# Two buffers for a rotating row of scales, a reordered panel of weight preparation, and a reordered start in a fused attention and quantized FFN kernel

**Profile.** How to read it: one execution, slowest core, us unless ns; L and a number is a source line. 1 busy time by engine, 2 the same in 40 slices (tenths; PEclk the granted TensorE clock), 3 DMA queues, 4 the chain that set the end, 5 groups by cost and what they waited for, 6 DMA issues and landing times.

```text
span 644.6 us, 9715 instructions; the slowest of 8 cores (639.0 to 644.6 us)
## 1 busy us (share of the span) xinstructions
PE 607.9 (94%) x3392; PEld 300.9 (47%) x3392; DVE 408.6 (63%) x685; ACT 262.8 (41%) x491; POOL 34.2 (5%) x68
## 2 busy tenths in 40 slices
PE   6598999999999999999999899999999999999992
PEld 6355444444444444444444455555555444444442
DVE  4674977776677777773100345788887654888566
ACT  3573222233332222223010266676877412654331
POOL 0100000001011000002110000000000000000000
PEclk8798999999999999999999999999999999999997
DMA  8996999999999999972999593376433595062314
GB/s 261 266 195 208 192 191 175 181 190 196 196 200 187 211 226 174 177 140 55 150 172 170 97 171 100 100 206 152 94 98 78 177 261 147 31 202 95 98 66 130
DMA packets 54113, 103.46 MB, mean 161 GB/s; under 512 B 35633, under 2 KB 35633, under 8 KB 50225
## 3 DMA queue, kind: packets, MB, share of 16 engines
q0 software_dynamic: 9216, 33.56, 35.3%
q1 hardware_dynamic: 42674, 60.90, 33.3%
q10 hardware_dynamic: 2176, 8.39, 4.6%
HBM read 111.21 MB, written 16.79 MB: 199 GB/s over the span
## 4 chain that ended last, share of the span: by engine, by line
PE 52%; DVE 21%; issue 9%; ACT 9%; DMA 7%; DVEq 1%; SPq 0%; ACTq 0%; POOLq 0%
PE pF L935 17%; PE pF L912 17%; PE pF L830 11%; ACT wkz L383 8%; DVE kM L567 6%; DVE wkf L605 5%; DMA wqb<-wqkv 5%; DMA xbuf<-x_att 2%; PE pF L848 2%; DVE kSm L591 1%; DVE kSm L577 1%; PE pF L869 1%; DVE kRow L599 1%; PE pF L893 1%; PE pH L879 1%
## 5 line engine op out<-in xcount | busy, mean ns | idle before, releaser
L830 PE MATMUL pF<-aT,wqb 128*128 128x512 bf16 x1504 | 329.7, 379 | 6.9 <-DVE kT L539 3.5
L830 PEld LDWEIGHTS pF<-aT,wqb 128*128 128x128 bf16 x1504 | 145.2, 98 | 184.8 <-issue 14.8
L383 ACT ACTIVATE wkz<-wkf 128x2048 f32<-128x2048 f32 x16 | 58.8, 3673 | 156.1 <-DVE wkf L605 156.1
L912 PE MATMUL pF<-wpq,qT 128*128 128x512 bf16 x512 | 119.6, 379 | 0.0
L935 PE MATMUL pF<-kq,xqT 128*128 128x512 bf16 x496 | 107.2, 379 | 1.2 <-DVE xr L638 1.2
L935 PEld LDWEIGHTS pF<-kq,xqT 128*128 128x128 bf16 x496 | 48.5, 98 | 59.9 <-issue 1.6
L912 PEld LDWEIGHTS pF<-wpq,qT 128*128 128x128 bf16 x512 | 47.7, 98 | 47.2
L611 DVE SCALAR_TENSOR_TENSOR kqr<-wkz,kRow 128x2048 bf16<-128x2048 f32 x16 | 36.7, 2291 | 41.6 <-ACT wkz L383 41.6
L393 ACT ACTIVATE Ebuf<-pF,cols 128x128 bf16<-128x128 f32 x128 | 45.4, 368 | 24.6 <-DVE cols L619 24.5
L683 DVE SCALAR_TENSOR_TENSOR tt<-pF,cols,bqb 128x512 f32<-128x512 f32 x31 | 23.2, 749 | 32.9 <-PE pF L935 32.9
L539 DVE CAST vT<-pF 128x512 bf16<-128x512 f32 x16 | 10.9, 687 | 51.0 <-PE pF L830 51.0
(11 more groups left out here) (79 smaller groups left out, 495.8 us busy)
## 6 DMA issues: line engine op xcount, KB each, us to landing
wqb<-wqkv POOLq DMA_DIRECT2D x48, 512.0 KB, 11.3
wkf<-wk SPq DMA_DIRECT2D x16, 1024.0 KB, 9.0
xbuf<-x_att SPq DMA_DIRECT2D x8, 1024.0 KB, 16.8
kq_spill<-kqr SPq DMA_DIRECT2D x16, 512.0 KB, 10.9
wpq<-wp POOLq DMA_DIRECT2D x16, 512.0 KB, 14.7
xr<-x_res ACTq DMA_DIRECT2D x8, 1024.0 KB, 6.7
kq<-kq_spill SPq DMA_DIRECT2D x4, 2048.0 KB, 11.0
out<-xr SPq DMA_DIRECT2D x7, 1024.0 KB, 4.9
```

Of the source, the lines that this page charges most:

```text
L383: inc(s.activation(wkz.rearrange("p (c n) -> p c n", c=NC), wkf[ft % 2].rearrange("p (n c) -> p c n", c=NC), AF.Copy, bias=MAGIC), "kZ")
L830: mm = tn.matmul(pF[QBANK[j]][:, :], wqb[e % NW][:, 128 * c:128 * (c + 1)], aT[:, 8192 * h + 512 * c: 8192 * h + 512 * (c + 1)], start=(c ...
L912: mm = tn.matmul(pF[SLOTB[f % 3]][:, :], sT[:, 2048 * b + 128 * m: 2048 * b + 128 * (m + 1)], wpq[u][:, 512 * m:512 * (m + 1)], start=(m = ...
```

**Old kernel.**

- time, median of 3 runs: 646.19 us (645.93 to 646.96)
- profiled execution, own time: 646.25 us
- its span, slowest core (core 2): 644.6 us (cores 639.0 to 644.6)
- TensorE matmul (PE) busy: 607.9 us, 94%
- VectorE (DVE) busy: 408.6 us, 63%
- ScalarE (ACT) busy: 262.8 us, 41%
- GpSimd (POOL) busy: 34.2 us, 5%
- matmuls of the columns (L830): 329.7 us busy, 6.9 us idle before
- DMA: 103.46 MB, mean 161 GB/s
- mean granted TensorE clock, core 2: 0.980

**Task.**

```python
# layer: attention per token over its 16 heads' rows, then a quantized FFN
def fake_quant(x, bits, axes):
    qmax = 2.0 ** (bits - 1) - 1.0
    amax = jnp.max(jnp.abs(x), axis=axes, keepdims=True)
    scale = jnp.where(amax > 0, amax / qmax, jnp.ones_like(amax))
    q = jnp.clip(jnp.round(x / scale), -qmax, qmax) * scale
    return x + jax.lax.stop_gradient(q - x)

x = x + attention(layernorm(x))      # qkv = xn @ w_qkv.T, 16 heads of 128, softmax, @ w_proj.T
                                     # att = einsum('bnid,bnjd->bnij', q, k) * scale
xq = fake_quant(layernorm(x), 8, -1)
kq = fake_quant(kernel, 8, 0)        # [2048, 2048], one scale per output column
y = relu(xq @ kq + fake_quant(bias, 8, -1))
x = x + fake_quant(y, 8, -1)
```

**Change tried.** kRow, the row of scales and their reciprocals, becomes two buffers used in turn. In a panel of four jobs, k_scale now stands in the first, k_quant of the panel before in the second, k_mult in the third, and ScalarE's k_round in the fourth; before, k_quant and k_scale stood in the first, k_mult in the second and k_round in the third. The loads of the projection tiles move by two columns, one of them behind the last column. Column 0 is asked for when x tile 1 has landed. The zeros' products grow from 96 and 24 to 144 and 32, with 12 after the third transpose, and the first job's 16 matmuls are split around the transpose of tile 3.

```diff
@@ -46,8 +46,8 @@
 
 
 
-WP_WITH = {20: (0, 0), 23: (0, 1), 26: (1, 0), 29: (1, 1), 39: (0, 2), 40: (0, 3),
-           41: (1, 2), 42: (1, 3), 43: (2, 0), 44: (2, 1), 45: (2, 2), 46: (2, 3)}
+WP_WITH = {20: (0, 0), 23: (0, 1), 26: (1, 0), 29: (1, 1), 41: (0, 2), 42: (0, 3),
+           43: (1, 2), 44: (1, 3), 45: (2, 0), 46: (2, 1), 47: (2, 2)}
 
 SLOTB = (0, 1, 5)
 
@@ -115,7 +115,8 @@
     kM = A("kM", [128, 128], F32, offset=204800)
     kMT = A("kMT", [128, 128], F32, offset=205312)
     kE = A("kE", [128, 256], F32, offset=205824)
-    kRow = A("kRow", [128, 256], F32, offset=206848)
+    kRow = [A(f"kRow{i}", [128, 256], F32, offset=206848 + 2048 * i)
+            for i in range(2)]
     kSm = A("kSm", [128, 32], F32, offset=207872)
 
     sT = qT
@@ -328,15 +329,16 @@
 
             for e in range(NE):
                 if e < 5:
-                    g.wait_ge(S_(f"xL{e + 2}"), 16)
+                    g.wait_ge(S_(f"xL{e + 2 if e else 1}"), 16)
                 if e >= NW:
                     g.wait_ge(S_("qMM"), JIDX[(e - NW, 1)] + 1)
                 wq_load(e)
-                if e == 39:
+                if e == 41:
                     g.wait_ge(S_("kSp0"), 128)
                     g.wait_ge(S_("kSp1"), 128)
                 if e in WP_WITH:
                     wp_load(*WP_WITH[e])
+            wp_load(2, 3)
             for i in range(4):
                 g.wait_ge(S_("qMM"), JIDX[(NE - TAILE + i, 1)] + 1)
                 wp_load(3, i)
@@ -467,7 +469,7 @@
                 if j % 2 == 1:
                     q_evac(j)
                 ft, ph = (j - PREP0) // PREPN, (j - PREP0) % PREPN
-                if ph == 2 and 0 <= ft < NC:
+                if ph == 3 and 0 <= ft < NC:
                     k_round(ft)
             for sl in range(NS + 2):
                 if sl >= 3 and sl - 3 < NG:
@@ -596,12 +598,12 @@
                     kSm[:, 20:28].unsqueeze(2).broadcast_to([128, 8, 32])),
                     "vS")
                 wt(v, h)
-                return inc(v.transpose(kRow[:, :], kE[:, :]), "vS")
+                return inc(v.transpose(kRow[ft % 2][:, :], kE[:, :]), "vS")
 
             def k_mult(ft, h):
                 wt(v, h)
                 w3 = wkf[ft % 2].rearrange("p (n c) -> p n c", c=NC)
-                rb = kRow[:, 128:256].unsqueeze(2).broadcast_to([128, 128, NC])
+                rb = kRow[ft % 2][:, 128:256].unsqueeze(2).broadcast_to([128, 128, NC])
                 inc(v.tensor_tensor(w3, w3, rb, ALU.mult), "kSc")
 
             def k_quant(ft):
@@ -611,7 +613,7 @@
                 inc(v.scalar_tensor_tensor(
                     kqr[ft % 2].rearrange("p (c n) -> p c n", c=NC),
                     wkz.rearrange("p (c n) -> p c n", c=NC), MAGIC,
-                    kRow[:, 0:128].unsqueeze(1).broadcast_to([128, NC, 128]),
+                    kRow[ft % 2][:, 0:128].unsqueeze(1).broadcast_to([128, NC, 128]),
                     ALU.subtract, ALU.mult), "kQ")
 
             def row_max(g):
@@ -724,11 +726,11 @@
                 if j == 6:
                     bias_quant()
                 ft, ph = (j - PREP0) // PREPN, (j - PREP0) % PREPN
-                if ph == 0 and 1 <= ft <= NC:
-                    k_quant(ft - 1)
                 if ph == 0 and 0 <= ft < NC:
                     h_ks = k_scale(ft)
-                if ph == 1 and 0 <= ft < NC:
+                if ph == 1 and 1 <= ft <= NC:
+                    k_quant(ft - 1)
+                if ph == 2 and 0 <= ft < NC:
                     k_mult(ft, h_ks)
             for sl in range(NS + 1):
                 if sl < NG:
@@ -835,7 +837,7 @@
                 if c1 == NC:
                     inc(mm, "qMM")
 
-            def q_tiles(j, t0, t1):
+            def q_tiles(j, t0, t1, a=0, b=NC):
 
                 e, h = JOBS[j]
                 tn.wait_ge(S_(f"wL{e % NW}"), 16)
@@ -843,13 +845,13 @@
                     wait_job_evac(tn, QPREV[j])
                 tn.wait_ge(S_("aEvV"), 4 * h + t1)
                 tn.wait_ge(S_("aEvS"), 4 * h + t1)
-                for c in range(NC):
+                for c in range(a, b):
                     c0 = 8192 * h + 512 * c
                     mm = tn.matmul(pF[QBANK[j]][:, 128 * t0:128 * t1],
                                    wqb[e % NW][:, 128 * c:128 * (c + 1)],
                                    aT[:, c0 + 128 * t0:c0 + 128 * t1],
                                    start=(c == 0), stop=(c == NC - 1))
-                if t1 == 4:
+                if t1 == 4 and b == NC:
                     inc(mm, "qMM")
 
             def scores(g):
@@ -965,14 +967,15 @@
                               aTT[0][:, 0:128], start=True, stop=True)
 
             tn.wait_ge(S_("vZ"), 1)
-            warm(96)
+            warm(144)
             tn.wait_ge(S_("cL"), 16)
             for t in range(3):
                 a_transpose(t)
-                if t < 2:
-                    warm(24)
-            q_tiles(0, 0, 3)
+                warm(32 if t < 2 else 12)
+
+            q_tiles(0, 0, 3, 0, 12)
             a_transpose(3)
+            q_tiles(0, 0, 3, 12, NC)
             q_tiles(0, 3, 4)
             for j in range(1, 4):
                 q_part(j, 0, NC)
```

**Effect.** Run time went down by 1.7%.

The changed kernel takes 636.04 us by the median where the kernel before took 646.09 us beside it. One run of the changed kernel fell in a slower state (753.04 us, four cores at a granted clock of 0.82 to 0.85) and stays out of the ratio; the others took 634.86 to 636.12 us. The ratio is 0.9833, 95% interval 0.9816 to 0.985, so 10 to 11 us or 1.7% faster. The forecast was 639.8 us with a range of 637 to 643.

What follows compares the result with a forecast made beforehand. TensorE was taken to set the pace nearly throughout, so only its waits could be won: 4.0 + 1.7 + 0.7 = 6.4 us saved, giving 639.8 us, range 637 to 643.

Steps and rivals of the forecast that it cites:

- first term: Stage of the 48 weight columns: the VectorE-ScalarE panel loop of 14.73 us falls behind TensorE's 14.21 us pace, saving 4.0 us.
- second term: Late load of a column: last spill done some 12 us sooner, two fewer tiles ahead, saving about 1.7 us.
- third term: Start: the first column's 5.0 us wait shrinks, but full transfers land the third column about as before; 0.7 us saved.
- strongest rival: Earlier first column delays x tiles, sooner panels crowd transfers; later columns 8 us late, 648 us; slower overall given 0.03.

**Why the prediction missed low.**

The forecast was a sum of three savings: 4.0 us for a loop between VectorE and ScalarE that holds TensorE up, 1.7 us for a late column load, 0.7 us for the start. The direction and the first two mechanisms held; of the third, one statement was wrong. The time fell 3.8 us below the forecast of 639.8 us and 1 us below its range. The step that failed is the size of the first term (4.0 us forecast, 6.9 to 7.4 us measured), and after it the third (0.7 us forecast, 2.0 us measured).

**The main cause: a closed loop between VectorE and ScalarE.** With one buffer of scales, a panel of the FFN weight went round a circle of last product, scales, multiply, rounding, next last product in 14.73 us, while TensorE's four jobs beside it need 13.82 us. VectorE and ScalarE also evacuate TensorE's results, each in its own order of work, so once the slack of the PSUM banks was used up TensorE went at the loop's pace. The loop ran slower than TensorE from about 88 us on (its last products on core 2 came at 88.30, 103.40, 118.11 us and on to 266.14 us, 14.8 us apart in the mean), but TensorE's first listed stop ended only at 203.60 us: the lead hid the first panels. The chain of waits of the kernel before, cut to 190 to 300 us on core 2, shows it: TensorE has 7.0% of it.

```profile
by line: ACT wkz L383 23.4%; issue 22.9%; DVE kM L567 14.6%; DVE wkf L605 12.6%; PE pF L830 7.0%; DVE kSm L591 3.2%; DVE kSm L577 3.1%; DVE kRow L599 2.9%; DVE kMT L570 2.1%; DVE kE L594 1.9%; DVE kSm L572 1.9%; DVEq L177 1.3%; DVE kSm L580
```

With two buffers and the rounding moved beside the next scales, the same chain (60 to 360 us, core 5) is TensorE's:

```profile
by line: PE pF L832 99.4%; PE pF L871 0.2%; ACT vT L378 0.2%; PE pF L872 0.1%; PE pH L881 0.1%; issue 0.1%; ACTq L371 0.0%
```

That it is the loop, and not the new places of the evacuations or the clock, a run settled that kept the old order and the single buffer and only halved the rounding (3.67 to 1.94 us): it was 7.9 us faster than the kernel before, and the panels and loads of the change with the old start were 8.1 us faster. Not run is the second buffer with the old order. By the program it should bring nothing: VectorE would still do a panel's last product, which waits for the rounding, ahead of the next panel's scales. So the gain belongs to the new order, which needs the second buffer; that is argued, not shown.

**The first term, forecast 4.0 us, measured 6.9 us on core 0** (7.2 and 7.4 us on the two other cores where only the loop held TensorE). The forecast added up the waits that the list shows, 3.5 us in six stops and 0.5 us in one. It also took the 14.21 us of busy time as what TensorE needs for four jobs. The waits are short of the loss, and the busy time is more than the need. The shown busy time is that of overlapping records: a matmul of 128x512 lasts 379 ns by its record, but the next begins 216 ns after it. Four jobs are 64 such starts, 64 x 0.216 = 13.82 us, which is the step that the changed kernel's panels keep. The 14.21 us are 63 such steps, the last record's 379 ns and a short stop of 0.23 us, told below. So a panel lost 14.73 - 13.82 = 0.91 us. Seven panels make 6.4 us, and one stop was longer by 0.37 us (0.89 us shown, where the others show 0.52 or 0.53; 4.0 us in all on core 2, 4.2 us on core 0). The middle stretch of core 0 has 6.9 us, 301.41 - 294.52. A stop in the list leaves out 379 - 216 = 163 ns of it, since the last matmul's record runs on over the time in which its successor should have begun.

The list also left out a second, shorter stop per panel altogether. ScalarE's evacuations wait behind its rounding, and TensorE stops as the first of them ends at about 207.1 us. The kernel before, ScalarE's timeline and then the busy time of each engine in a tenth of a microsecond:

```profile
203.00 3.67 ACT L383 ACTIVATE wkz<-wkf 128x2048 f32<-128x2048 f32 x1 [10.11 <-DVE wkf L605]
206.57 1.05 ACT L376 CAST kT<-pF 128x512 bf16<-128x512 f32 x2
```

```profile
core 2: us, PE busy (x) PEld busy (x) DVE busy (x) ACT busy (x) POOL busy (x), PEclk, DMA share, GB/s
207.20:207.30 0.10, 0.03 (x2) 0.05 (x2) 0.09 (x1) 0.10 (x1) 0.00 (x0) 1.00 0.54 82
```

TensorE's busy 0.03 of 0.10 us there is a stop of 0.07 us shown and 0.07 + 0.16 = 0.23 us lost, and VectorE's stop is 0.53 + 0.16 = 0.69 us: together 0.92 us, the 0.91 us above. That ScalarE's evacuation ended this second stop is read from the times; no row names it. The starts of the single matmuls in the trace of core 2 show a step of about 0.23 us too much beside each of the seven stops. So each panel's loss came in two stops, and the list shows one.

The Trainium skill says in "TensorE: Matmul & The Clock Gate", on why back-to-back is faster than the latency suggests, that the drain of one matmul overlaps the next, so a stream costs about 216 ns each at 512 columns. By that the trace agrees: 13.82 us for 64, at a granted clock of 1.00. The Trainium skill, in the section on the back-to-back issue gap of the same page, gives about 131 ns for a stream in a real kernel, by which four jobs would take 8.4 us (an estimate from the page). The trace disagrees, and the measurement decides.

**The second term, the late last column, forecast 1.7 us.** It was right in kind, and its size depends on the core: the last column held four of the eight cores before, by 0.62 to 2.00 us shown; the middle stretch was 302.62 us in the mean, so beyond the loop's 6.9 to 7.4 us about 1 us went there and to other late releases, and up to 2.3 us on the slowest cores. This split is read from the stretches: every run that freed the loop also lost the late column. The forecast counted two fewer projection tiles ahead of that column as part of the reason. They were not: with the old list of loads put back the changed kernel took 0.984 of the time before (0.9826 to 0.9853), as the change itself (0.9833), and no core waited. The earlier last spill did it: forecast some 12 us sooner, it let GpSimd's queue go on 10.6 us sooner, or 15.8 us with the old list, and the queue waits 1.28 us, or 12.51 us, instead of 20.09 us. In the kernel with half of the rounding, which has the old list too, no core waited for a late column either.

**The third term, the start, forecast 0.7 us, measured 2.0 us alone.** The forecast said that the transfers are full and that the third column would land when it did before. The first half is true (a DMA share of 0.95 to 1.04 between 10 and 50 us, after). The second is wrong. By the column loads' times from issue to landing, the third column landed at 38.9 us and not at 40.7 us in the mean of the cores, and TensorE's third column job begins 2.4 us sooner (41.39 to 39.02 us). It did so though it was asked for 3.5 us later (23.06 to 26.55 us), for the queue asks for each further column only when the next x tile has landed, and those came later. The fourth column already landed 0.6 us later than before (44.3 to 44.9 us). The x tiles come by another queue, and VectorE pays there: its waits for them before its statistics are 12.4 to 18.1 us on the eight cores after, against 7.1 to 9.2 us before. With column 0 asked for sooner and nothing else changed they were 11.4 to 16.4 us, with the zeros and the split alone 7.1 to 8.4 us, so the load does it. On the slowest core after:

```profile
L514 DVE BATCH_NORM_STATS2 cols<-xbuf 128x6 f32<-128x512 f32 x32 | 19.8, 680 | 18.1 <-DMA xbuf<-x_att 18.1
```

Of the 2.4 us at the third job, 1.3 us were left at job 5 in these two profiles; on the chip of the runs with parts of the change job 5 came 1.9 us sooner with the new start than with the old one (55.34 against 57.23 us, the other parts old in the first and new in the second). The Trainium skill's "DMA: Bandwidth & Descriptors", under queues, rings and completion order, says that each DMA engine takes turns between the queues that have work. Both queues' landings agree with that; no run here isolates it. Asking for column 0 one tile sooner was worth 1.7 us of it by itself, the longer zeros' products and the split 0.5 us, inside the uncertainty.

**The strongest rival**, that an earlier column 0 and sooner panels would crowd the transfers and make later columns late by 8 us, did not come: the landing of a column load on the slowest core fell from 11.3 to 8.1 us at the median, and no core waited for a column after job 5.

In sum on the medians: 8.1 us for the panels with the loads behind them and 2.0 us for the start, 10.1 us, where the two kernels were 10 to 11 us apart; the forecast had 5.7 and 0.7 us.

**What to carry to other kernels.**

Where two engines pass a tile back and forth through one buffer, add up the circle from one operation to the same one of the next tile, and compare it with the pace of the engine that it runs beside, taken from starts and not from busy time. If the circle is longer, a second buffer gains only if the order of work also puts the other engine's step beside something else, and the gain is the difference of the two paces times the tiles that run after the lead is used up. Here that was 0.91 us times 7, though 16 panels went round the loop. It was more than the waits in the list add up to. A late transfer further on may be the same delay again: look for what the queue waited on before changing its list.

**What the runs showed of the hardware that was not expected.**

- A stop of TensorE among 128x512 matmuls costs 163 ns more than the idle time the profile gives, and stops of less than that can vanish from the lists: one per panel showed only as 0.07 us of idle time in a fine window.
- The first job's 16 matmuls of 128x384 took 4.17 to 5.28 us before, where TensorE had stood idle for 3.6 to 5.0 us before them and the granted clock from 28 to 32 us was 0.50 to 0.60. In the changed kernel they took 2.92 us (2.11 + 0.81) on seven of eight cores, after 0.8 to 2.2 us of idle time and at a granted clock of 1.00; on the eighth, after 2.9 us of idle time and at 0.60, 4.49 us. More zeros' products alone, with the split, left the idle time at 3.9 to 4.5 us and the 16 at 3.8 to 5.1 us. Hardly any of this reached the end: that run gained 0.5 us, with an interval up to nothing.
- With full transfers, the changed kernel asked for one load 3.5 us sooner (16.63 to 13.15 us, mean of the cores). That load's use moved by 1.7 us (28.94 to 27.19 us) and the use of the load two behind it by 2.4 us, at the price of the other queue. With that line changed alone, on another chip, the load was asked for at 12.65 us and used at 25.45 us, and the one two behind was used at 38.66 us.
